# A two-layer CIN tower: three moves in the order of its stages, and the last tile's second layer in two halves

**Profiler page.** The page is one execution under the profiler, slowest core; times in us unless marked ns, Lnnn a source line. Parts: engine busy times, 40 slices in busy tenths (PEclk is TensorE's granted clock), DMA queues, the critical chain, the costliest instruction groups (busy, mean ns, idle before and its releaser), DMA issues.

```text
span 230.1 us, 2000 instructions; the slowest of 8 cores (226.5 to 230.1 us)
## 1 busy us (share of the span) xinstructions
PE 211.1 (92%) x610; PEld 106.0 (46%) x613; DVE 158.7 (69%) x171; ACT 57.3 (25%) x101; POOL 121.6 (53%) x159
## 2 busy tenths in 40 slices
PE   0295999999399999999999999999999999999996
PEld 0143788654244444444444444444444663444454
DVE  4075769764836999945998899389939964199412
ACT  2024316117400360008104500350036210450011
POOL 2788888888888898888889898500000000000000
PEclk9999999999979999999999999999999999999999
DMA  6612463298059559859838992992893000000000
GB/s 133 174 22 48 134 144 77 46 229 177 5 125 244 113 133 235 170 119 223 177 63 201 227 252 71 216 238 49 201 219 71 3 0 0 0 0 0 3 0 0
DMA packets 12486, 26.12 MB, mean 114 GB/s; under 512 B 5151, under 2 KB 7512, under 8 KB 11836
## 3 DMA queue, kind: packets, MB, share of 16 engines
q1 hardware_dynamic: 8278, 23.80, 44.0%
q0 software_dynamic: 2560, 0.66, 3.6%
q10 hardware_dynamic: 1638, 1.53, 3.0%
HBM read 24.82 MB, written 1.16 MB: 113 GB/s over the span
## 4 chain that ended last, share of the span: by engine, by line
PE 72%; issue 0%; DVE 0%; ACT 0%; DVEq 0%
PE ps L477 67%; PE ps L515 1%; PE ps L499 1%; PE ps L548 1%; PE ps L464 1%; PE ps L508 0%; PE ps L541 0%; PE ps L521 0%; PE ps L494 0%; DVE weighted L900 0%; PE ps L527 0%; PE ps L455 0%; PE ps L554 0%; ACT score L708 0%; DVEq L167 0%
## 5 line engine op out<-in xcount | busy, mean ns | idle before, releaser
L477 PE MATMUL ps<-z,w1s 128*128 128x512 f32 (+1 forms) x360 | 143.0, 551 | 3.2 <-DVE z L783 3.1
L783 DVE TENSOR_TENSOR z<-rots,y 128x1024 f32<-128x1024 f32 (+1 forms) x80 | 88.0, 1150 | 29.3 <-ACT y L656 23.6
L477 PEld LDWEIGHTS ps<-z,w1s 128*128 128x128 f32 x360 | 68.3, 192 | 72.5 <-issue 66.1
L424 POOL DMA_INDIRECT wide_rows<-tables,idx x50 | 66.7, 1334 | 13.5 <-POOL strip L419 13.0
L477 PE MATMUL ps<-z,w0s 128*128 128x512 f32 (+1 forms) x126 | 51.0, 546 | 0.0
L656 ACT ACTIVATE y<-ps,bias 64x512 f32<-64x512 f32 (+1 forms) x18 | 11.4, 633 | 106.9 <-PE ps L477 90.6
L424 POOL DMA_INDIRECT rows<-tables,idx x30 | 30.3, 1010 | 12.0 <-POOL strip L419 5.7
L477 PEld LDWEIGHTS ps<-z,w0s 128*128 128x128 f32 x126 | 23.3, 190 | 22.9 <-issue 20.8
L419 POOL MEMSET strip<- 128x256 f32 x75 | 24.4, 325 | 0.1
L660 ACT ACTIVATE y<-ps,bias 32x512 f32<-32x512 f32 (+1 forms) x36 | 22.7, 630 | 0.9
L783 DVE TENSOR_TENSOR z<-rots 128x1024 f32<-128x1024 f32 (+1 forms) x20 | 20.7, 1086 | 0.7 <-DMA rots<-copies 0.5
(11 more groups left out here) (56 smaller groups left out, 53.9 us busy)
## 6 DMA issues: line engine op xcount, KB each, us to landing
rots<-copies SPq DMA_DIRECT2D x64, 192.0 KB
rots<-copies SPq DMA_DIRECT2D x20, 256.0 KB
rots<-copies SPq DMA_DIRECT2D x12, 96.0 KB
rots<-copies SPq DMA_DIRECT2D x15, 64.0 KB
w1s<-w_all SPq DMA_DIRECT2D x1, 896.0 KB
wide_rows<-tables,idx POOLq DMA_INDIRECT x50
copies<-turned ACTq DMA_DIRECT2D x15, 40.0 KB
top<-wt SPq DMA_DIRECT2D x1, 512.0 KB
```

Source lines behind the costliest of these rows:

```text
L424: pool.indirect_dma_start(row_of(t, j), None, tables, bass.IndirectOffsetOnAxis(ap=idx[:, at:at + 1], axis=0))\
L477: last = nc.tensor.matmul(acc(layer, t)[:, 0:cols(t)], weights, z[:, n % NZ, c, 0:cols(t)], start=first_step and c == 0, stop=final and c ...
L783: nc.vector.tensor_tensor(z[:, n % NZ, 0:w, 0:c], operand, factor.unsqueeze(1).to_broadcast([128, w, c]), ALU.mult).then_inc(z_made, 1)
```

**Old kernel.**

| | before |
|---|---|
| time, median of 3 runs | 231.88 us (231.05 to 237.1) |
| the profiled execution's own time | 231.86 us |
| its span on the slowest core (core 4) | 230.1 us |
| spans of the cores | 226.5 to 230.1 us |
| mean granted TensorE clock of cores 0 to 7 | 1.000, 0.993, 1.000, 1.000, 0.993, 0.993, 0.993, 0.985 |
| PE busy | 211.1 us (92%) |
| DVE busy | 158.7 us (69%) |
| ACT busy | 57.3 us (25%) |
| POOL busy | 121.6 us (53%) |

**Computes.**

```python
# e: (2048, 39, 16), one row of 16 numbers from each of 39 tables for every example
def _cin_layer(h, h0, W, b):
    z = jnp.einsum('bhd,bmd->bhmd', h, h0)            # all products of rows
    z = z.reshape(z.shape[0], -1, z.shape[-1])
    y = jnp.einsum('oc,bcd->bod', W, z) + b[None, :, None]
    return jax.nn.relu(y)
y0 = _cin_layer(e, e, W0, b0)                         # 39 x 39 -> 128
next_hidden, direct0 = (y0[:, :64, :], y0[:, 64:, :])
direct1 = _cin_layer(next_hidden, e, W1, b1)          # 64 x 39 -> 128
z = jnp.sum(jnp.concatenate([direct0, direct1], axis=1), axis=-1)   # (b, 192)
h = jnp.concatenate([z, dense_ctx], axis=1)           # (b, 208)
h = jnp.maximum(h @ W_top1 + b_top1, 0.0)             # 512
h = jnp.maximum(h @ W_top2 + b_top2, 0.0)             # 256
y = h @ W_top3                                        # (b, 1)
```

**Modification.** The preparation of tile 3 (rests, transposition, base) goes from behind steps 1, 2 and 3 of the loop of tile 2 to behind steps 3, 4 and 5, and the transposition of tile 4 from behind step 10 to behind step 12. For tile 1, the transposition goes from ahead of the loop of tile 0 to behind its step 3, the folding of the halves from behind step 1 to behind step 4, and the base from behind step 3 to behind step 5; its rests stay where they were. ScalarE writes y of tile 0 ahead of its roundings for tile 1, and the relus that only the sums need behind them. Layer 1 of the last tile is done as 20 steps of half the examples (256 columns each) in place of 10 of 512, into two PSUM banks; each half has its own write-out and its own sum over d.

```diff
-LAST_ORDER = [(1, i) for i in range(S1)]
+LAST_ORDER = [(1, i) for i in range(2 * S1)]
...
-PREPARE = {1: ((0, -1), (0, -1), (0, 3)), 2: ((1, 2), (1, 4), (1, 5)), 3: ((2, 1), (2, 2), (2, 3)),
-           4: ((2, 10), None, None), 5: ((3, 9), None, None), 6: ((4, 6), None, None)}
+PREPARE = {1: ((0, -1), (0, 3), (0, 5)), 2: ((1, 2), (1, 4), (1, 5)), 3: ((2, 3), (2, 4), (2, 5)),
+           4: ((2, 12), None, None), 5: ((3, 9), None, None), 6: ((4, 6), None, None)}
...
-FOLD_AT = (0, 1)
+FOLD_AT = (0, 4)
...
+def halved(t, layer):
+    return layer == 1 and t == NT - 1
+
+def step_cols(t, layer):
+    return cols(t) // 2 if halved(t, layer) else cols(t)
...
+def step1(i):
+    return STEPS1[i % S1]
...
 def chunks(layer, i):
+    i = i % S1 if layer else i
...
             def products(n):
                 t, layer, i = order[n]
                 fresh = layer == 0 or t >= len(accs[1])
+                half, i = divmod(i, S1)
                 first_step, final = i == 0, i == (S1 if layer else S0) - 1
+                w = step_cols(t, layer)
                 if first_step and t and fresh:
-                    pe.wait_ge(y1_out if layer else y0_out, t - 1 if layer else 3 * t)
+                    pe.wait_ge(y1_out if layer else y0_out, t + half - 1 if layer else 3 * t)
                 pe.wait_ge(z_made, n + 1)
                 for c, s in enumerate(chunks(layer, i)):
                     weights = w1s[:, s, :] if layer else w0s[:, s, :]
-                    last = nc.tensor.matmul(acc(layer, t)[:, 0:cols(t)], weights, z[:, n % NZ, c, 0:cols(t)],
+                    last = nc.tensor.matmul(acc(layer, t + half)[:, 0:w], weights, z[:, n % NZ, c, 0:w],
                                             start=first_step and c == 0,
                                             stop=final and c == len(chunks(layer, i)) - 1)
...
-                pe.wait_ge(feat1_last, 1)
+                pe.wait_ge(feat1_last, 2)
...
             def layer0_out(t):
+                ys_out(t)
+                relus0_out(t)
...
             def layer1_out(t):
-                act.wait_ge(w_done, number[(t, 1, S1 - 1)] + 1)
                 if t >= 2:
                     act.wait_ge(feat_made, t - 1)
-                nc.scalar.activation(relus[:, t % 2, 0, 0:cols(t)], acc(1, t)[:, 0:cols(t)], ACT.Relu, bias=bias1[:, :])\
-                    .then_inc(y1_out, 1)
+                w = step_cols(t, 1)
+                for half in range(2 if halved(t, 1) else 1):
+                    act.wait_ge(w_done, number[(t, 1, S1 - 1 + S1 * half)] + 1)
+                    nc.scalar.activation(relus[:, t % 2, 0, half * w:(half + 1) * w], acc(1, t + half)[:, 0:w],
+                                         ACT.Relu, bias=bias1[:, :]).then_inc(y1_out, 1)
...
             prepare(0)
             base_out(0)
+            act.wait_ge(biases_in, 16 * BIASES)
+            ys_out(0)
             prepare(1)
-            act.wait_ge(biases_in, 16 * BIASES)
-            layer0_out(0)
+            relus0_out(0)
             base_out(1)
...
-                factor = y2[:, t % 2, STEPS1[i][1], 0:c] if layer else bent_of(t)
+                factor = y2[:, t % 2, step1(i)[1], 0:c] if layer else bent_of(t)
+                if halved(t, layer):
+
+                    mine = slice(i // S1 * HALF, (i // S1 + 1) * HALF)
+                    nc.vector.tensor_tensor(
+                        z[:, n % NZ, 0:w, 0:c // 2].rearrange("p k (d b) -> p k d b", d=D),
+                        operand.rearrange("p k (d b) -> p k d b", d=D)[:, :, :, mine],
+                        factor.rearrange("p (d b) -> p d b", d=D)[:, :, mine].unsqueeze(1)
+                        .to_broadcast([128, w, D, HALF]), ALU.mult).then_inc(z_made, 1)
+                    return
...
+            def last_sum1(half):
+                w, at = step_cols(NT - 1, 1), STARTS[NT - 1] + HALF * half
+                dve.wait_ge(y1_out, NT + half)
+                src = relus[:, (NT - 1) % 2, 0, half * w:(half + 1) * w]
+                nc.vector.tensor_reduce(feats[:, 0, at:at + HALF], src.rearrange("p (d b) -> p b d", d=D),
+                                        mybir.AxisListType.X, ALU.add).then_inc(feat1_last, 1)
...
-            last_sum(1)
+            for half in range(2):
+                last_sum1(half)
```

More of the change, by code:

```diff
@@ L94 @@
 assert all(bent(p + k) == (bent(p) + k) % F for p, n in BENT_PIECES for k in range(n))
+def step1(i):
+    return STEPS1[i % S1]
 def chunks(layer, i):
+    i = i % S1 if layer else i
     return [c for c in (2 * i, 2 * i + 1) if c < (C1 if layer else C0)]
 def slots_of(layer, i):
-    j = STEPS1[i][0] if layer else i
+    j = step1(i)[0] if layer else i
     return [s for s in (2 * j, 2 * j + 1) if s < (SLOTS if layer else C0)]
@@ L649, in layer0_out, with ys_out @@
             def layer0_out(t):
+                ys_out(t)
+                relus0_out(t)
+            def ys_out(t):
                 act.wait_ge(w_done, number[(t, 0, S0 - 1)] + 1)
@@ L661, in layer0_out, with relus0_out @@
                         .then_inc(y0_swapped, 1)
+            def relus0_out(t):
+                w = cols(t)
                 if t >= 2:
@@ L764, in pair_products @@
                         dve.wait_ge(base_made, t + 1)
-                if layer and STEPS1[i] == (0, 1):
+                if layer and i < S1 and STEPS1[i] == (0, 1):
                     dve.wait_ge(y0_swapped, 4 * (t + 1))
@@ L841, in sum_over_d, with last_sum0 @@
                                         mybir.AxisListType.X, ALU.add).then_inc(feat_made, 1)
[L843 to L851, removed]
+            def last_sum0():
+                dve.wait_ge(y0_out, 3 * NT)
+                nc.vector.tensor_reduce(feats[H1:128, 1, STARTS[NT - 1]:B],
+                                        relus[H1:128, (NT - 1) % 2, 1, 0:cols(NT - 1)].rearrange("p (d b) -> p b d", d=D),
+                                        mybir.AxisListType.X, ALU.add).then_inc(feat0_last, 1)
+            def last_sum1(half):
[4 more added lines that the diff above has]
+                                        mybir.AxisListType.X, ALU.add).then_inc(feat1_last, 1)
             nc.vector.memset(top1b[:, :], 0.0).then_inc(blanked, 1)
@@ L891, in _ @@
                     if t == NT - 1 and p == 3:
-                        last_sum(0)
-            last_sum(1)
+                        last_sum0()
+            for half in range(2):
+                last_sum1(half)
             dve.wait_ge(mlp_in, 16 * MLPS)
```

**After the run.** The kernel now needs 1.5% more time.

The changed kernel is slower: 234.96 us median (233.64 to 235.2, four executions) against 231.47 us, a ratio of 1.0153 with a 95% interval of 1.0093 to 1.0213. Timed again in twelve executions it came to 1.0072 (1.0024 to 1.0120). Both intervals lie above 1, and neither timing shows a loss of 2%. The ratios compare fast executions alone (an execution over 1.5% above the fastest of its kernel is left out, which here takes three of the twelve), while the medians in microseconds are over all executions: in the second timing 234.82 us against 232.11 us. The forecast was 227.7 us. The executions spread over more than one level: of the twelve, three took 231.7 to 232.6 us and nine 234.4 to 237.4 us. The time is that of the slowest of eight cores.

A forecast was written before the change was run, and what follows sets the result against it. TensorE, 92% busy, was taken to bound the kernel nearly everywhere. For the slowest core -3.4 - 1.6 + 0.6 - 0.1 = -4.5 us, about -4.2 us since other cores then lie as high: 227.7 us, range 226.0 to 230.3.

The forecast's parts named there:

- The gain at tile 3: Tile 3's preparation two steps later: two steps of products fill the hole where TensorE idles 3.64 us, about 3.4 us saved.
- the strongest one to the other side: Tiles 4 to 7: gathers and rotations do not move, so 3.4 us return as waits; tile 1 stalls too; about 233 us.
- The clock: Behind the hole at tile 3: without it the fall of the granted clock should go too, about 1.6 us more gained.
- Tile 0 and tile 1: Base of tile 1 behind the wait for weights: about 0.3 us lost; later rotations: perhaps 0.3 us more waiting.
- The end: Last tile: halves shorten write-out and sum by some 0.7 us, but TensorE's own queue leaves only 0.1 us gained.

**Why the prediction was wrong.**

**Main cause.** The change removed a hole in TensorE's work at tile 3 (1.5 to 3.7 us on seven of the eight profiled cores before), and with it the slack that had hidden later waits. VectorE works in order. It waits for gathered table rows ahead of the transpositions of tiles 5 and 7, and products that TensorE needs next stand behind these waits. At tile 5 the wait itself was little longer than before (4.2 to 5.0 us on three cores; before, 3.4 to 4.2 us on four, with no idle time of TensorE), but TensorE came to it 3 to 4 us earlier, idled 2.9 to 3.3 us and then ran at a granted clock of 0.61 to 0.64 for some 4.4 us; these cores ended at 228.8 to 229.6 us, as the cores before did. At tile 7 the usual wait of 3.9 to 4.7 us did no harm even now. The slowest core of each of two profiled executions waited 9.99 and 10.71 us there: one gather had occupied GpSimd for 9.9 us, and the rows landed about 3 us later than on any waiting core before; TensorE idled 5.28 and 5.72 us, and the tile of the first took 31.34 us where an undisturbed one takes 23.17 us. On that core TensorE was about 3.3 us earlier than the median core before (y of the tile ahead was written at 119.0 us against 122.3 us), so by estimate some 3 of the 5.28 us are slack that was gone and some 2 us the later rows. Since the time is that of the slowest of eight cores, it went up (1.0153 and 1.0072 in two timings) although in the second timing the median core ended 1.2 us earlier. What shows that the place of the wait makes the loss: with only the transpositions of tiles 7 and 8 put behind the next products, the changed kernel took 231.3 us where it took 234.82 us as it was, both timed beside the kernel before at 232.11 us (0.9986 of it, 0.9950 to 1.0021), and cores of 232.5 us or more fell from 13 in 96 to 1 in 96. The whole gain did not come back by this, as the holes at tile 5 stayed (up to 3.03 us).

**The gain at tile 3: right.** The forecast said that two steps of products would fill the hole and save about 3.4 us, and that the fall of the clock behind it would go. Sixteen matmuls ran without a gap, and cores that met no later hole ended at 224.4 and 224.7 us with a mean clock of 1.000, against 226.5 to 230.1 us before. But it was read from one core and counted for all: core 7 before ended at 229.4 us with an idle time of only 0.59 us at this place, and had lost its time at 25 us, in front of layer 1 of tile 0 (4.32 us idle, granted clock 0.51 in the 5 us behind).

**The step that failed: carrying this gain to the end.** The sum let everything behind tile 3 move forward by the whole gain, with no term for what VectorE waits for later. The way in which it could be given back, waits for gathers whose landing does not move, stood in the forecast as the strongest one to the other side, at about 233 us, and was left out of the range of 226.0 to 230.3 us. It is what happened at tile 5. On the slowest core it was worse than that, as the rows of tile 7 landed later than before. The evidence was in the trace of before: I had looked at core 4 only, where VectorE waited 0.52 us and 0.76 us for these rows, while cores 0, 1, 2, 3, 5 and 6 waited 3.85 to 4.88 us at tile 7, and cores 0, 3, 5 and 6 waited 3.42 to 4.21 us at tile 5. Against a gain of 3.4 us these are not small numbers. Core 4 was the slowest core, but not for its gathers.

**The clock: the term was used on one side only.** It was counted as a gain of 1.6 us where the old hole goes, and not as a price where a new one may come. TensorE was idle for 5.28 us, its granted clock was 0.58 in the 6.3 us behind that, and it was 1.00 again in the 4 us behind those; behind 2.94 us of idle time it was 0.61 in 4.4 us. The fall does not follow from the length of the hole alone: before, holes of 3.18 and 3.74 us at tile 3 left the clock at 1.00 on two cores, and one of 3.64 us was followed by 0.72 in 6 us on a third. The Trainium skill, "TensorE: Matmul & The Clock Gate", Part 1 (The HAM clock gate), says that the throttled state is the default and that activity releases it; the fall behind idle time and the return to 1.00 once work went on agree.

**Tile 0 and tile 1: small, but not the loss that was forecast.** The forecast took 0.6 us lost, for the base of tile 1 standing behind the wait for the second part of the weights and for later rotations. Y of tile 2, which closes this stretch, was written at 50.7 us before and 50.5 us after (medians of the cores), so no such loss shows; and the idle time in front of layer 1 of tile 0, 2.8 to 4.3 us on four of the cores before, was 1.9 to 2.1 us on all eight after. With these moves and the halves but without the one at tile 3, the kernel measured 1.0007 (0.9978 to 1.0037), so in the time it is nothing.

**The end: right.** The forecast gave the halves 0.1 us, since TensorE's own queue ran until the sum was needed. After the change the sum was ready 0.5 us before TensorE took it up, and the stretch from the first matmul of the top network to the last row of ScalarE went from 5.99 us to 5.88 us.

**What stays open.** The move at tile 3 alone measured 1.0003, the rest alone 1.0007, and both together 1.0072 and 1.0153; why together they are worse than either is not settled. The second timing lies 0.006 above the sum of the two parts (1.0010), where the three intervals together leave some 0.007 open, so there it may be chance; the first lies 0.014 above it, where they leave 0.008. Nor is it settled why a gather stalls: in 24 profiled cores with the old hole the longest gather of tile 7 took 4.25 us, in 40 without it seven took 9.9 to 15.7 us. Such stalls are not new with the change: at tile 8 one took 9.90 us on a core of the kernel before. The seven begin 0.7 to 2.1 us behind the first transfer of the rotations of tile 6 on these seven cores, but with the old hole gathers of only 4.2 us begin 0.5 to 2.5 us behind the same transfers, so this lag does not tell the long ones apart, and no run took either away. Whether the change made the long stalls more frequent or the eight traces happened to catch them so is open.

**What to carry to other kernels.**

A hole in the busiest engine is also slack for everything behind it: before counting its removal as gained, look for every later wait on something that will not move, on all cores, and compare its length with the gain. A wait for a transfer on an in-order engine belongs behind the work that the bottleneck needs next; where it stands can matter more than how long it is (a gather stalled for 15.66 us left no hole and one of 13.93 us a hole of 1.6 us where the transposition stood later, one of 9.92 us cost 8 us where it stood earlier). And on eight cores look at the spread: a change can move the median core down and the time up.

**What the runs showed that I had not expected.**

A single gather instruction of GpSimd, most often about 0.95 us, took 4.2 us on some cores of every kernel, and 9.9 to 15.7 us on some cores of most of them; around one of 9.92 us the core's DMA engines were busy (share 0.95 in a window of 16.4 us). The Trainium skill, "DMA: Bandwidth & Descriptors", SWDGE vs HWDGE vs iDMA, describes such gathers as descriptors that a GpSimd core computes and appends to a ring which the DMA engines drain; that a full ring is what holds it up is my guess, and no run here shows it.
